# Causal attention block: where the mask products and the diagonal maximum chunks stand in TensorE's order

### What is the reference?

```python
scores = jnp.einsum('bhsd,bhtd->bhst', q_full, k_full) * scale
mask = jnp.tril(jnp.ones((seq, seq), bool))
scores = jnp.where(mask[None, None], scores, jnp.finfo(scores.dtype).min)
attn = jax.nn.softmax(scores, axis=-1)
out = jnp.einsum('bhst,bhtd->bhsd', attn, v)
```

### Which lines change?

The two mask products of a diagonal unit are issued directly behind the wait for the seed, in front of the unit's first score product, instead of one behind each half's three score products. Within each item the chunks are dealt out anew to the same places: diagonal chunks go first to places at the end of a round that has more than one chunk and neither shifts nor query products, so that weigh products come next. The number and the shapes of all instructions stay.

```diff
--- before.py
+++ after.py
@@ -91,6 +91,22 @@
 PREP_AT = {r + n: (p, n) for p, r in enumerate(PREP_ROUND) for n in range(4)}
 ITEM_MAX_AT = {FIRST_UNIT[i] - AHEAD: i for i in range(NI)}
 assert len(SHIFT_AT) == len(ITEM_MAX_AT) == NI and len(PREP_AT) == 4 * len(PAIRS)
+
+
+def before_values(c):
+
+    r = CHUNK_ROUND[c]
+    return c == CHUNKS_AT[r][-1] and len(CHUNKS_AT[r]) > 1 and r not in SHIFT_AT and PREP_AT.get(r, (0, 3))[1] == 3
+
+
+
+for _k in range(NI):
+    _at = range(FIRST_CHUNK[_k], FIRST_CHUNK[_k + 1])
+    _rest = [CHUNKS[c] for c in _at if CHUNKS[c][2] != ITEMS[_k][1]]
+    _diagonal = [CHUNKS[c] for c in _at if CHUNKS[c][2] == ITEMS[_k][1]]
+    _places = sorted(_at, key=lambda c: not before_values(c))[:BT]
+    for _c in _at:
+        CHUNKS[_c] = (_diagonal if _c in _places else _rest).pop(0)
 
 
 WORK_ORDER = []
@@ -865,6 +881,10 @@
                     if half == 0:
                         e = "v" if seed_on_vector(u) else "a"
                         pe.wait_ge(seeded[e], SEEDS[e][u + 1])
+                        for n in range(0 if d is None else 2):
+                            on = (d + n) * P
+                            pe.matmul(s_pair[u % 2][:, n, on:on + P], mask16[:, :], ident16[:, :], start=False, stop=False,
+                                      skip_group_check=True)
                         if u == FIRST_UNIT[item]:
                             pe.wait_ge(q_lo_ok, item + 1)
                     at = min(live(u, half), 2 * P)
@@ -872,11 +892,7 @@
                     keys = [w[h][:, (j + half) * P:(j + half) * P + P] for w in (kt_hi, kt_lo)]
                     q = [w[:, item // 2 % Q_SLOTS, h, at:] for w in (q_hi, q_lo)]
                     for m, (a, b) in enumerate(((0, 0), (0, 1), (1, 0))):
-                        last = pe.matmul(to, keys[a], q[b], start=False, stop=(m == 2 and d is None), skip_group_check=True)
-                    if d is not None:
-                        on = (d + half) * P
-                        last = pe.matmul(s_pair[u % 2][:, half, on:on + P], mask16[:, :], ident16[:, :], start=False, stop=True,
-                                         skip_group_check=True)
+                        last = pe.matmul(to, keys[a], q[b], start=False, stop=(m == 2), skip_group_check=True)
                     last.then_inc(s_done, 1)
 
                 def weigh(u):
```

### What did one profiled run look like?

One profiled execution on the slowest core, in us unless ns is written; L12 is line 12 of the kernel. 1 busy time (PEld: TensorE's weight loads), 2 busy tenths in 40 slices (PEclk: granted clock), 3 DMA queues, 4 the chain that ended last, 5 costly groups with the idle time before them and its releaser, 6 DMA issues. The chain is left out here.

```text
span 1327.3 us, 23952 instructions
## 1 busy us (share of the span) xinstructions
PE 1208.6 (91%) x9452; PEld 957.0 (72%) x9452; DVE 889.2 (67%) x1836; ACT 790.8 (60%) x1166; POOL 688.2 (52%) x569
## 2 busy tenths in 40 slices
PE   2765999999999999999999999999999867989897
PEld 2653677777777677777777777777777666878886
DVE  2533776776676777767677776767766567677676
ACT  1163467777777777777777777777787733222222
POOL 0122366667666666766666676666676742111100
PEclk9876799999999999999999999999999987999899
DMA  9202010000100200110020010002000040000000
GB/s 276 75 0 64 9 42 17 1 17 28 31 17 1 58 2 17 31 28 17 2 58 1 17 36 23 17 1 58 2 17 2 1 159 1 1 16 1 17 17 16
DMA packets 57679, 39.65 MB, mean 30 GB/s; under 512 B 7744, under 2 KB 57152, under 8 KB 57408
## 3 DMA queue, kind: packets, MB, share of 16 engines
q1 hardware_dynamic: 51216, 33.94, 8.8%
q10 hardware_dynamic: 6352, 4.19, 1.3%
HBM read 33.66 MB, written 4.46 MB: 29 GB/s over the span
## 5 line engine op out<-in xcount | busy, mean ns | idle before, releaser
L777 DVE TENSOR_REDUCE gates<-bank 128x1 f32<-128x512 f32 (+3 forms) x640 | 384.5, 608 | 218.8 <-PE bank L850 144.9
L669 POOL TENSOR_TENSOR pt_lo<-pt 128x1024 f16<-128x1024 f32 x192 | 371.1, 1938 | 227.8 <-ACT pt L726 227.0
L726 ACT ACTIVATE pt<-pair 128x1024 f32<-128x1024 f32 x192 | 196.3, 1023 | 135.8 <-PE pair L875 134.7
L717 ACT ACTIVATE pair<-shift 128x1024 f32<-128x1024 f32 x256 | 263.4, 1029 | 12.2 <-ACT pt L730 0.4
L893 PE MATMUL bank<-values,pt 128*128 128x129 f16 x2176 | 235.1, 222 | 10.1 <-DVE rowsum L809 10.0
L893 PEld LDWEIGHTS bank<-values,pt 128*128 128x128 bf16 x2176 | 191.5, 97 | 62.2 <-issue 34.4
L895 PE MATMUL bank<-values,pt_lo 128*128 128x65 f16 x2176 | 223.8, 192 | 0.0
L675 POOL TENSOR_TENSOR pt_lo<-pt 128x512 f16<-128x512 f32 (+3 forms) x256 | 178.8, 721 | 72.1 <-ACT pt L730 71.6
L895 PEld LDWEIGHTS bank<-values,pt_lo 128*128 128x128 f16 x2176 | 193.8, 98 | 0.0
L730 ACT ACTIVATE pt<-pair 128x512 f32<-128x512 f32 (+3 forms) x256 | 111.5, 437 | 76.9 <-PE pair L878 76.5
L875 PE MATMUL pair<-q_hi,kt_a_hi 128*128 128x512 f32 (+1 forms) x320 | 134.6, 421 | 0.0
(11 more groups left out here) (217 smaller groups left out, 2331.0 us busy)
## 6 DMA issues: line engine op xcount, KB each, us to landing
turn_by<-rope_cos_by_feature SPq DMA_DIRECT2D x64, 128.0 KB, 3.0
turn_by<-rope_sin_by_feature SPq DMA_DIRECT2D x64, 128.0 KB, 3.1
xs<-in_L_attn_x ACTq DMA_DIRECT2D x1, 2048.0 KB, 24.9
lat<-in_L_attn_w_o SPq DMA_DIRECT2D x1, 2048.0 KB, 26.3
xs_again<-in_L_attn_x SPq DMA_DIRECT2D x1, 2048.0 KB, 8.1
out<-xs_again SPq DMA_DIRECT2D x4, 512.0 KB, 2.8
lat<-in_L_wmod SPq DMA_DIRECT2D x1, 1536.0 KB, 15.7
lat<-in_L_attn_w_qb SPq DMA_DIRECT2D x1, 1152.0 KB, 7.6
```

The source lines that it names most:

```text
L669: pool.tensor_tensor(out=pt_lo[:, at].rearrange("p a n -> p (a n)"), in0=full, in1=cut(full), op=ALU.subtract).then_inc(low_ok, 1)
L717: act.activation(s_pair[u % 2][:, :, :], shift[:, item % SHIFTS:item % SHIFTS + 1, :].to_broadcast([P, 2, BW]), ACT.Copy).then_inc(seeded[ ...
L726: act.activation(pt[:, at], s_pair[u % 2][:, :, :], ACT.Exp).then_inc(exp_done, 1)
L777: dve.tensor_reduce(out=mx[:, item % MAXIMA, t, part:part + 1], in_=work_of(w)[:, 0:n * P], axis=AXX, op=ALU.max).then_inc(work_seen["v"], 1)
```

### How fast was the old version?

| | |
|---|---|
| time, median of 3 runs | 1333.49 us (1332.36 to 1334.62) |
| the profiled execution: time, span | 1329.14 us, 1327.3 us |
| TensorE matmul busy | 1208.6 us (91%), 9452 instructions |
| TensorE weight load busy | 957.0 us (72%) |
| VectorE busy | 889.2 us (67%) |
| ScalarE busy | 790.8 us (60%) |
| GpSimd busy | 688.2 us (52%) |
| mean granted TensorE clock | 0.958 of full speed |

### What did the forecast say?

TensorE was taken to bound the attention stage; 12.8 us (first halves), 11 us (second halves) and 6 us (diagonal chunks) gave 30 us gross, less a fifth to a quarter 23 us, so 1310 us, likely 1300 to 1323.

### What happened to the run time?

Faster: a run takes 1.5% less time than it did.

| | before | after |
|---|---|---|
| time, median of 4 runs | 1333.86 us | 1312.24 us (1311.59 to 1316.80) |
| ratio of after to before | | 0.9849, 95% interval 0.9828 to 0.9870 |
| the profiled execution: time, span | 1329.14, 1327.3 us | 1312.18, 1310.4 us |
| TensorE matmul busy | 1208.6 us, 91% | 1185.7 us, 90% |
| TensorE weight load busy | 957.0 us, 72% | 952.5 us, 73% |

The account below looks back on a forecast made before the run.

Parts of the forecast that it names:

- the price of a mask product: Attention scores: distance between starts, not its 231 ns; 0.04 us itself, plus 0.10 us on the f32 product behind it.
- The predicted 0.10 us a step: TensorE in the attention: each way back from 16-bit to f32 products costs about 0.10 us.
- the mask products cost as little in front: In front of the unit, behind weigh products: the mask products stay at about 0.04 us each, the way back already paid.
- The count of steps back to f32: Attention: 128 removed with first halves' mask products, perhaps 110 with second halves', 60 of 256 with diagonal chunks' mask products.
- a fifth to a quarter of the gross 30 us is lost: Attention: faster TensorE meets GpSimd's low parts, VectorE's maxima and row sums sooner, leaving 23 us of 30 us.
- The 6 us for the diagonal chunks: Diagonal chunks' own mask products, more often followed directly by weigh products: 60 of 256 newly so, 6 us.
- The strongest counter-case of the prediction: Attention: 0.10 us is slack moving into a VectorE or GpSimd wait, crowded maxima release banks later; 1337 us; slower 0.05.

### Why was the prediction right in size, and where it was not?

The main cause of the gain: in the attention TensorE pays 0.08 us for the first f32 product behind a (narrow) 16-bit one, and moving the two mask products of a diagonal unit behind the 16-bit weigh products makes two such payments needless. With this move alone the kernel took 1322.59 us, 11.5 us less than before, and its attention was 12.3 us shorter. Where nothing else held a round (50 diagonal rounds with two chunks and neither shift nor query products), each became 0.160 us shorter, twice 0.08 us. Putting each mask product behind the first score product of its half, where it still stands alone, gave 1333.62 us, nothing. An earlier release of ScalarE and GpSimd isn't the cause: with the mask products in front TensorE's weight loads waited 12.8 us for GpSimd's low parts, and 11.3 us before.

Point by point:

- That TensorE sets the pace in the attention, and that the price of a mask product is to be read from the starts around it: right in the main. Other engines did hold it up for some 4% of the attention, as cutting every maximum on VectorE to 128 columns took 37 us off the kernel before. From an f32 chunk product to the score product behind it are 0.315 us where a 16-bit product stands ahead of the chunk and 0.238 us where an f32 product does (means over 104 and 146 of them in the trace before, all of 512 columns). The predicted 0.10 us a step was 0.08 us.
- That the mask products cost as little in front: right. From the first of a pair to the score product behind it are 0.085 us; two single ones cost 0.078 us (twice the median of 0.039 us).
- The count of steps back to f32 that the change removes: 246 with the mask products, predicted as 238, and 55 with the diagonal chunks, predicted as 60. Right.
- That a fifth to a quarter of the gross 30 us is lost: this is the step that failed. The attention became 16.1 us shorter, so nearly half was lost. Part of this is the smaller price: 301 x 0.08 = 24 us. Another microsecond of the 16.1 is a matter of the clock: the first round of the attention took 4.00 us before at 1.2 GHz (granted clock 0.50) and 2.92 us after at 0.70, and 3.04 us in the kernel that has each mask product behind the first score product of its half and saved nothing. So 15 of 24 us arrived, and nearly two fifths were lost. The prediction named GpSimd's low parts, VectorE's row sums and VectorE's maxima, with figures for the first two, and those two didn't grow. What grew was the third, for which it had no figure: shift and query products need the work bank of the round's first chunk, and its maximum is on VectorE. The weight loads' waits of these products on it went from 12.7 to 35.2 us. In the 61 diagonal rounds without such products the change saves 0.13 us a round, in the 66 with them 0.05 us. With every maximum cut to 128 columns the latter save 0.14 us.
- The 6 us for the diagonal chunks: with the new chunk order alone the kernel took 1328.93 us, 4.1 us less. The size is near, the reason was wrong, so this term came out by luck. The steps it removes stood before shift and query products, which wait for VectorE and pay for their first f32 product after a wait anyway. Its gain of 4.0 us lies in full rounds, and 3.0 of it in two rounds of 192, where waits of 1.6 and 1.2 us on VectorE's row sums are gone. In the whole change the gain of the full rounds goes from 3.8 to 0.4 us when every maximum is cut to 128 columns, so it is time on VectorE's side. What brings the remaining microsecond is open: the new order wasn't tried alone with the maxima cut.
- That the whole landed at 1312.24 us, 2 us from the forecast of 1310, was in part luck: it owes 4 us to something the forecast did not contain. The experts behind the attention ran 257.5 us at a granted clock of 0.94, and 263.4 to 264.1 us at 0.91 in four other kernels with the same experts (the mean of stretches at 1.2 and at 2.4 GHz). A run of the changed kernel with a mean clock of 0.957 took 1316.80 us. Why the clock is granted more often there in this kernel is open; no run was made for it.

The strongest counter-case of the prediction, that the 0.10 us is slack in front of a wait on VectorE, is what happened, in great part, in half of the diagonal rounds. It was given as all or nothing, and was neither. One experiment reached the nothing: with both mask products behind the unit's first score product 121 steps are gone, yet the kernel took 1332.52 us, since the first chunk starts 0.14 us later and the diagonal rounds with shift or query products are longer by 0.04 us.

The 16-bit weight loads take 96 to 98 ns in these traces and the f32 ones 189 to 197 ns. The Trainium skill, "TensorE: Matmul & The Clock Gate", section "Weight-path perf modes — Fast Weight Load (FWL) and DoubleRow", says that a faster weight load is in force for 128 weights unless the type is FP32, and gives about 2 times as measured; the traces agree. In a run of f32 products each load starts with the product before it, 0.23 us ahead of its own product at 512 columns and 0.12 us ahead at 256. Behind a 16-bit product it starts only some 0.03 us ahead (after the change, 594.67 and 594.70 us). That is 0.09 us less than in the run of 256 columns, which fits the 0.08 us; that this is the cause was argued and not tested. Nor was it tested whether the 16-bit type matters or only that those products are short, 65 to 129 columns against at least 256.

TensorE's busy share was 91% before and 90% after, and says nothing of this change. The Trainium skill, "Perfetto Trace Analysis", section "Identifying the Most-Contended Engine", warns that matmul busy time isn't a good measure of how close a kernel is to its peak, and prefers the share of weight loads, beside that of the peak FLOPs; here that share went from 72% to 73% while the time fell by 1.5%, so it moved the right way and told little.

### What carries over to other kernels?

Price a product in a mixed stream by the distance between starts around it, and keep products of one kind together: here each way back from narrow 16-bit products to f32 cost 0.08 us. Then ask in each kind of round what ends it. Where a later product reuses the bank of an early one, what is put in front of the early one is paid in full and what is saved behind it is not. And before crediting a change with its whole measured difference, compare the stages that it leaves alone, and the clock of the rounds at a stage's start.

### What did the runs show that was not expected?

- With both mask products behind the first score product, one step saved in a diagonal round and a first chunk put 0.14 us later gave nothing together (ratio 1.0000, 0.9989 to 1.0011).
- After a wait, an f32 product of 512 columns pays the same as behind a 16-bit product: 0.34 us for a shift product in either case, and 0.24 us behind an f32 product without a wait.
- Two of the 192 full rounds hold 3.0 of the 3.8 us that full rounds gained.
- The same experts took from 257.2 us (granted clock 0.95) over 261.0 us (0.92, with short maxima in the kernel before) to 264.1 us (0.91), a difference larger than that of the new chunk order.
